# Score banks taken by head, two banks for the other products, and a new order inside a slot, in the second layer of a two-layer transformer kernel

## The chip, the cores and the metric

The kernel runs on one core of one Trainium2 chip. The metric is the device time of one execution in microseconds (us). Before the change, three executions took 1187.07, 1187.39 and 1190.44 us; the median, 1187.39 us, is the number to compare with. All arithmetic is in 32-bit floats.

## The reference

Input `x` is 4 sequences of 512 rows of 128; the context is 4 sequences of 154 rows of 96. Two layers follow each other, each with a layer norm ahead of self-attention, cross-attention to the context, and an MLP, and a residual around each. The first layer has 16 heads of 8, the second 16 heads of 64:

```
def _L1_xattn_ref(x, context, ...):
    def _attn(xq, xc, Wq, Wk, Wv, Wo, bo):
        q, k, v = (xq @ Wq), (xc @ Wk), (xc @ Wv)       # reshaped to 16 heads of 64
        scores = jnp.einsum('bnhd,bshd->bhns', q, k) * 64 ** (-0.5)
        attn = jax.nn.softmax(scores, axis=-1)
        out = jnp.einsum('bhns,bshd->bnhd', attn, v).reshape(B, N, 1024)
        return out @ Wo + bo
    x = _attn(_ln(x, g1, b1), _ln(x, g1, b1), Wq1, Wk1, Wv1, Wo1, bo1) + x
    x = _attn(_ln(x, g2, b2), context, Wq2, Wk2, Wv2, Wo2, bo2) + x
    x = _geglu_ff(_ln(x, g3, b3), Wp, bp, Wf, bf) + x   # a * gelu(gate), 512 wide
```

The change is in the second layer's attention alone.

## The kernel before

All engines follow one timetable, worked out when the program is built. It has 431 steps `g`; each engine walks through `for g in range(LAST)` and at each step issues what its loop names, in that order, with semaphores between engines. An engine never passes over a waiting instruction, so the order in the loop body is the order on the engine.

The second layer's attention is 192 slots, one per step from `g = START[FIRST_1] = 220` on. A slot `n` is one tile of 128 queries for two heads (self-attention, 512 keys) or for four heads (cross-attention, 154 keys). Eight runs follow each other: self, self, context, self, self, context, context, context. A self run has 32 slots (8 units of 4 tiles), a context run 16. The three places where a self run hands over to a context run or back lie at slots 64, 80 and 144.

A slot goes through four stages.

- PE: `scores(n)` puts two heads' scores into two banks of PSUM (`ps_a`).
- DVE: `maxima(n)`, one reduction over both banks, gives the negated row maxima.
- ACT: `exps(n)`, the exponents into `p` in SBUF. Then DVE: `normalise(n)` divides by the row sums.
- PE: `prob_transposes(n)` into the two banks `ps_b`, ACT: `copy_transposed(n)`, and PE: `values`, which runs for a whole unit later (in self runs two tiles of keys at a time, in every second slot).

Stages are offset by slots: at step `g` ACT does the exponents of slot `g - LAG_E` (1), DVE normalises `g - LAG_N` (2), PE transposes `g - LAG_T` (3) and ACT copies `g - LAG_C` (3). Scores have the four banks of `ps_a` in two pairs, `2 * (n % 2) + e` for head `e`, and `scores(n)` waits for all exponents of slot `n - 2` (`pe.wait_ge(exp_ready, n - 1)`).

Everything else on PE is a job: the products that make queries, keys and values (`q`, `k`, `v`), the output projections (`y`), transposes after a norm (`ln`), and the MLP (`gate`, `lin`, `out`). A job is placed at half step `x = 2 g` or `2 g + 1`. Up to slot 0 jobs go in turn to `ps_g` and to bank 3 of the scores; in the second layer all but the last MLP's go to `ps_g` alone. `product(job)` waits until the job before it in the same bank has been read out (`BEFORE[job]`). In self runs `q`, `k`, `v` stand at slots 0, 1 and 2 of a unit. `taker(job)` says which engine reads a job out: ACT `q`, `v`, `ln`; DVE `k`, `y`, `gate`, `lin`, `out`. A GELU of ACT over four `gate` results stands in `GELUS`, after the exponents, copies and evictions of its step; it needs two table loads, its own and the exponential's again.

`jobs_first(g)` decides whether the jobs of a slot stand ahead of its transposes (self runs, after the first slots) or behind them. At the program's end the last `lin` job fills bank 3 of the `BANK` numbering, and the last `out` job, which reads its result, goes to `ps_g`.

## Time and profile before

| | |
|---|---|
| Median of three executions | 1187.39 us |
| The profiled execution | 1187.85 us, span 1186.1 us |
| PE busy | 1120.5 us (94%) |
| PE weight loads busy | 577.5 us (49%) |
| DVE busy | 839.4 us (71%) |
| ACT busy | 784.3 us (66%) |
| Chain that ended last | PE 83%, DVE 7%, ACT 5%, issue 2% |

The second layer's attention runs from about 397 us to 1145 us. PE's records of matmuls include the time in the pipeline, so its busy share says little; when one group of matmuls starts and when the next one does is the safer reading. "Issue" is time that the profile can put down to no wait.

### The profile page before, as it was taken

Reading aid. Unit: us, or ns where it says so; the run is one execution under the profiler, and the core shown is the slowest. Engines: PE = TensorE matmul, PEld = TensorE weight load, DVE = VectorE, ACT = ScalarE, POOL = GpSimd, SP = SyncE. Lnnn points to the kernel's source line nnn. Section 1 sums busy time; section 2 is a strip of 40 time slices with the busy share of each in tenths; the row PEclk is TensorE's granted clock in tenths of the full one; section 3 lists DMA queues with packets and bytes.
Section 4 is the critical chain, followed back from the end, with each engine's and each line's share of the span. In section 5 each row is a group of like instructions: output and inputs, shape, how many; then the busy total and the mean of one; then the engine's idle time right before and its main releaser. Section 6 shows DMA issues by size and latency. Waiting matters only on the chain.

```text
span 1186.1 us, 20011 instructions
## 1 busy us (share of the span) xinstructions
PE 1120.5 (94%) x7168; PEld 577.5 (49%) x7168; DVE 839.4 (71%) x1818; ACT 784.3 (66%) x1778; POOL 105.0 (9%) x171
## 2 busy tenths in 40 slices
PE   4899999999998999999999999989999999999897
PEld 1334343445454454554554564435455456555454
DVE  4898989856664487666576877766657767887763
ACT  3277777687666676677577757765766785676661
POOL 6110111111122010000000000000000000000000
PEclk8599999999999999999999999999999999999999
DMA  3412231313310000000000000000000000000000
GB/s 104 98 43 54 60 74 42 86 24 88 78 31 3 1 2 1 1 1 1 1 1 1 1 1 1 1 1 9 2 1 1 1 1 1 1 1 1 1 9 19
DMA packets 17481, 25.10 MB, mean 21 GB/s; under 512 B 5352, under 2 KB 9448, under 8 KB 17000
## 3 DMA queue, kind: packets, MB, share of 16 engines
q1 hardware_dynamic: 15912, 22.00, 7.2%
q0 software_dynamic: 1472, 1.82, 0.6%
q8 instruction: 59, 0.97, 0.3%
q14 instruction: 38, 0.31, 0.1%
HBM read 7.72 MB, written 1.05 MB: 7 GB/s over the span
## 4 chain that ended last, share of the span: by engine, by line
PE 83%; DVE 7%; ACT 5%; issue 2%; POOL 1%; DMA 1%; SPq 0%; ACTq 0%; DVEq 0%; POOLq 0%
PE ps_a L1019 14%; PE ps_o L1063 10%; PE ps_g L796 8%; PE ps_o L995 7%; PE ps_b L1033 6%; PE ps_a L974 4%; PE ps_o L1067 4%; PE ps_b L949 4%; PE ps_g L806 3%; PE ps_g L829 3%; PE ps_g L906 3%; PE ps_b L1042 2%; PE ps_g L928 2%; DVE neg L1424 2%; PE ps_a L949 2%
## 5 line engine op out<-in xcount | busy, mean ns | idle before, releaser
L1435 DVE TENSOR_REDUCE neg_max<-ps_a 128x2 f32<-128x1024 f32 (+1 forms) x192 | 207.3, 1080 | 103.7 <-PE ps_a L1019 103.5
L1139 ACT ACTIVATE p_t<-ps_a 128x512 f32<-128x512 f32 (+1 forms) x384 | 207.8, 593 | 92.8 <-PE ps_a L974 90.3
L1184 ACT ACTIVATE p_t<-ps_b 128x512 f32<-128x512 f32 x320 | 177.8, 602 | 86.3 <-PE ps_b L1033 41.3
L1019 PE MATMUL ps_a<-k,q 64*128 64x512 f32 (+1 forms) x1024 | 197.0, 481 | 2.4 <-ACT p L1163 2.4
L1163 ACT ACTIVATE p<-ps_a,neg_max 128x512 f32<-128x512 f32 x256 | 175.2, 702 | 2.7 <-DVE neg_max L1435 2.3
L1033 PE MATMUL ps_b<-ident_r,p_r 128*128 128x128 f32 x1024 | 129.6, 271 | 0.1
L1033 PEld LDWEIGHTS ps_b<-ident_r,p_r 128*128 128x128 f32 x1024 | 98.7, 141 | 60.7 <-issue 56.6
L1019 PEld LDWEIGHTS ps_a<-k,q 64*128 64x128 f32 x1024 | 75.8, 187 | 100.9 <-issue 83.8
L1063 PE MATMUL ps_o<-p_t,v 128*64 128x512 f32 x512 | 124.1, 606 | 0.0
L1424 DVE TENSOR_REDUCE neg<-ps_b 128x1 f32<-128x512 f32 x171 | 112.3, 684 | 13.7 <-PE ps_b L949 12.0
L1446 DVE TENSOR_SCALAR p<-p,r_sum 128x512 f32<-128x512 f32 x256 | 117.5, 501 | 4.5
L796 PE MATMUL ps_g<-h_t,w 128*128 128x512 f32 x208 | 116.7, 643 | 1.6 <-DVE q_parts L1378 1.2
L949 PE MATMUL ps_b<-k,q 64*128 64x512 f32 (+1 forms) x341 | 104.0, 424 | 7.9 <-DMA k<-k_parts 5.5
L974 PE MATMUL ps_a<-q,k 64*128 64x512 f32 x384 | 101.4, 432 | 2.3 <-DMA q<-few_rows 1.6
L741 POOL TENSOR_TENSOR rstd<-var_eps,minus_half 128x4 f32<-128x4 f32 x24 | 25.0, 1043 | 781.8 <-DVE var_eps L1398 781.8
L1166 ACT ACTIVATE p<-ps_a,neg_max 128x154 f32<-128x154 f32 x256 | 79.0, 402 | 21.0 <-DVE neg_max L1435 20.8
L995 PE MATMUL ps_o<-p_t,v_own 128*32 128x256 f32 x1024 | 83.9, 400 | 1.8 <-issue 1.0
L949 PEld LDWEIGHTS ps_b<-k,q 64*128 64x128 f32 x341 | 48.0, 193 | 64.2 <-issue 45.2
L1202 ACT ACTIVATE q<-ps_g 128x512 f32<-128x512 f32 x64 | 38.7, 604 | 55.3 <-PE ps_g L796 55.1
L1209 ACT ACTIVATE v<-ps_g 128x512 f32<-128x512 f32 x48 | 28.7, 598 | 65.9 <-PE ps_g L806 62.8
L949 PE MATMUL ps_a<-k,q 64*128 64x512 f32 (+1 forms) x171 | 64.8, 419 | 2.7 <-DVE neg L1424 2.7
L1067 PE MATMUL ps_o<-p_t,v 128*128 128x512 f32 x128 | 65.6, 598 | 0.0
(163 smaller groups left out, 1493.2 us busy)
## 6 DMA issues: line engine op xcount, KB each, us to landing
q<-q_parts SPq DMA_DIRECT2D x128, 64.0 KB, 2.1
k<-k_parts SPq DMA_DIRECT2D x64, 64.0 KB, 2.1
w<-wimg_dram SPq DMA_DIRECT2D x2, 1024.0 KB, 5.4
k<-k_parts SPq DMA_DIRECT2D x64, 19.2 KB, 1.8
w<-wimg_dram SPq DMA_DIRECT2D x1, 1088.0 KB, 5.3
xs<-x_dram POOLq DMA_DIRECT2D x4, 256.0 KB, 4.2
out_dram<-xs SPq DMA_DIRECT2D x4, 256.0 KB, 2.2
w<-wimg_dram SPq DMA_DIRECT2D x1, 960.0 KB, 5.2
```

What stands on the lines that cost most here:

```text
L796: return pe.matmul(bank[:, 0:nk], W(f"w{kind}{a}", col, col + 128, rows), src[:, 0:nk], start=True, stop=True)
L949: last = pe.matmul(bank_max(n)[:, nk * v:nk * v + nk], q0[r % 2][64 * e:64 * e + 64, 2 * g4 + pp, 128 * t:128 * t + 128], k0[r % 2][64 * e ...
L974: pe.matmul(ps_a[:, bank_exp(r, n), :], k0[r % 2][64 * e:64 * e + 64, 2 * g4 + pp, 128 * kt:128 * kt + 128], q0[r % 2][64 * e:64 * e + 64, ...
L995: last = pe.matmul(ps_o[32 * j:32 * j + 32, cols], v0[a][:, q % 2, kt, col:col + 32], p_t[:, n % NPT, j, cols], start=gi == 0 and kt == 0 ...
L1019: last = pe.matmul(ps_a[:, 2 * (n % 2) + e, nk * pp:nk * pp + nk], q1[64 * e:64 * e + 64, par, pp, 128 * i:128 * i + 128], k1[64 * e:64 * ...
L1033: last = pe.transpose(ps_b[:, e, 128 * kt:128 * kt + 128].bitcast(F32R), p_r[:, n % NP, e, 128 * kt:128 * kt + 128], ident_r[:])
L1063: last = pe.matmul(ps_o[row:row + 64, :], v1[:, at % NV, kt, row:row + 64], p_t[:, 2 * par + e, kt, :], start=kt == 0, stop=kt == QT - 1)
L1139: act.activation(p_t[0:kn, m % NPT, 2 * pp + e, :], ps_a[0:kn, bank_exp(r, n), :], ACT.Exp).then_inc(exp0_done[e], 1)
L1163: last = act.activation(part, bank, ACT.Exp, bias=minus_max, scale=1.0, accum_out=row_sum[:, n % NR, e, 0:1])
L1184: act.activation(p_t[:, 2 * par + half, :, cols], ps_b[:, half, :].rearrange("k (n q) -> k n q", n=4), ACT.Copy).then_inc(pt_copied, 1)
L1424: dve.tensor_reduce(neg0[:, m % 2, u, e, pp:pp + 1], bank_max(n), AX.X, ALU.max, negate=True).then_inc(max0_done[e], 1)
L1435: dve.tensor_reduce(neg_max[:, n % NR, :, 0:np_], ps_a[:, banks, 0:np_ * nk].rearrange("q e (p k) -> q e p k", p=np_), AX.X, ALU.max, nega ...
```

## The change

Scores go by head through three banks in turn, 0, 1 and 3 (`SCORE_BANKS`), in the order of `HEAD_ORDER`; bank 2 of `ps_a` (number 3 in `BANK`) and `ps_g` take the jobs in turn for the rest of the program. DVE reduces each head by itself and ACT's exponents signal each head by itself. `LAG_E` becomes 0: ACT does the exponents of a slot in the same step as its scores. `scores(n)` waits for the first head's exponents of slot `n - 1`. In self runs PE does transposes, scores, values, jobs, and ACT does the copy ahead of the exponents. There `q` and `k` stand together in slot 1 of a unit and `v` in slot 3.

```diff
+SCORE_BANKS = [(0, 1), (0, 3), (1, 3)]
+HEAD_ORDER = [(0, 1), (1, 0), (0, 1)]
-LAG_E, LAG_N, LAG_T, LAG_C = 1, 2, 3, 3
+LAG_E, LAG_N, LAG_T, LAG_C = 0, 2, 3, 3
...
+                if is_own(r):
+                    for y, job in ([(x + 2, job) for job in first_jobs(u + 1)] if u + 1 < units(r) else []) + [
+                            (x + 6, ("v", r, u))]:
...
-TURNS = [_job for _x, _job in JOBS if T0[NQ] < _x // 2 < START[FIRST_1]]
-for _n, _job in enumerate(TURNS):
-    BANK[_job] = 3 * (_n % 2)
+for _n, _job in enumerate(_job for _x, _job in JOBS if T0[NQ] < _x // 2):
+    if not (_job[0] in ("gate", "lin") and _job[1:3] in LATE):
+        BANK[_job] = 3 * (_n % 2)
...
     def scores(r, u, i, n):
-                if n >= 2:
-                    pe.wait_ge(exp_ready, n - 1)
+                if n >= 1:
+                    pe.wait_ge(exp_ready, 2 * n - 1)
-                        last = pe.matmul(ps_a[:, 2 * (n % 2) + e, nk * pp:nk * pp + nk],
+                        last = pe.matmul(ps_a[:, SCORE_BANKS[n % 3][e], nk * pp:nk * pp + nk],
...
     PE, in each step:
+                if own_slot(g):
+                    if slot_at(g - LAG_T):
+                        r, _, _, n = slot_at(g - LAG_T)
+                        prob_transposes(r, n)
+                    scores(*slot_at(g))
                 (values of self runs)
-                if slot_at(g):
-                    scores(*slot_at(g))
-                if jobs_first(g): (jobs)
-                (transposes)
-                if not jobs_first(g): (jobs)
+                if not own_slot(g): (scores, then transposes)
+                (jobs)
...
     ACT, in each step:
+                if own_slot(g): (copy_transposed, then exps)
+                else: (exps, then copy_transposed)
+                evict(2 * g)
...
     exps:
-                act.wait_ge(max_ready, n + 1)
-                for e in range(2):
+                for v, e in enumerate(HEAD_ORDER[n % 3]):
+                    act.wait_ge(max_ready, 2 * n + v + 1)
...
-                last.then_inc(exp_ready, 1)
+                    last.then_inc(exp_ready, 1)
...
     maxima:
-                dve.tensor_reduce(neg_max[:, n % NR, :, 0:np_], ...)   # both banks at once
+                for e in HEAD_ORDER[n % 3]:
+                    dve.tensor_reduce(neg_max[:, n % NR, e, 0:np_], ...)
```

On PE, in a unit of a self run, the order before is the following (L1019 scores, L796 a `q` or `k` product, L806 the four `v` products, L1033 transposes, L1063 values).

```order
L1019 MATMUL ps_a<-k_63,q_62 128x512 [waits exp_ready,taken_by_dve,taken_by_act]
L1019 MATMUL ps_a<-k_63,q_62 128x512
L796 MATMUL ps_g<-h_t,w 128x512 [waits taken_by_act]
L1033 MATMUL ps_b<-ident_r,p_r 128x128 [waits pt_copied,probs_ready]
L1033 MATMUL ps_b<-ident_r,p_r 128x128 x3
L1033 MATMUL ps_b<-ident_r,p_r 128x128 [waits pt_copied]
L1033 MATMUL ps_b<-ident_r,p_r 128x128 x3
L1019 MATMUL ps_a<-k_63,q_62 128x512 [waits exp_ready]
L1019 MATMUL ps_a<-k_63,q_62 128x512
L796 MATMUL ps_g<-h_t,w 128x512 [waits taken_by_act]
```

Now the same stretch reads so (L1029 scores, L1073 values, L1043 transposes, L808 the `q` and `k` products):

```order
L1029 MATMUL ps_a<-k_63,q_62 128x512 [waits exp_ready,taken_by_dve,taken_by_act]
L1029 MATMUL ps_a<-k_63,q_62 128x512
L1073 MATMUL ps_o<-p_t,v_64 64x512 [waits o_copied,taken_by_act,pt_copied]
L1073 MATMUL ps_o<-p_t,v_64 64x512 x3
L1043 MATMUL ps_b<-ident_r,p_r 128x128 [waits pt_copied,probs_ready]
L1043 MATMUL ps_b<-ident_r,p_r 128x128 x3
L1043 MATMUL ps_b<-ident_r,p_r 128x128 [waits pt_copied]
L1043 MATMUL ps_b<-ident_r,p_r 128x128 x3
L1029 MATMUL ps_a<-k_63,q_62 128x512 [waits exp_ready]
L1029 MATMUL ps_a<-k_63,q_62 128x512
L808 MATMUL ps_g<-h_t,w 128x512 [waits taken_by_act,taken_by_dve]
L808 MATMUL ps_a<-h_t,w 128x512 [waits taken_by_act]
```

The values have moved from the start of a slot to behind its scores, and `q` and `k` stand side by side, in two banks.

On ACT, in a context run, before (L1166 exponents, L1184 and L1187 the two copies of transposed probabilities, L1202 a `q` result, L1209 a `v` result):

```order
L1202 ACTIVATE q_62<-ps_g 128x512 [waits scores_ready,gen_filled]
L1166 ACTIVATE p<-ps_a,neg_max 128x154 [waits pt_filled,max_ready]
L1166 ACTIVATE p<-ps_a,neg_max 128x154 x3
L1184 ACTIVATE p_t<-ps_b 128x4x128 [waits pt_filled]
L1187 ACTIVATE p_t<-ps_b 128x128 [waits pt_filled]
```

And now (L1178 exponents, L1196 and L1199 the copies, L1214 a `q` result):

```order
L1178 ACTIVATE p<-ps_a,neg_max 128x154 [waits max_ready,pt_filled]
L1178 ACTIVATE p<-ps_a,neg_max 128x154
L1178 ACTIVATE p<-ps_a,neg_max 128x154 [waits max_ready]
L1178 ACTIVATE p<-ps_a,neg_max 128x154
L1196 ACTIVATE p_t<-ps_b 128x4x128 [waits pt_filled]
L1199 ACTIVATE p_t<-ps_b 128x128 [waits pt_filled]
L1214 ACTIVATE q_62<-ps_g 128x512 [waits scores_ready,gen_filled]
```

The sequence reads the same, but the exponents are now those of the scores that PE has just made, where they were those of the slot before, and they wait twice.

The end of the program on PE, before (L928 the last `lin` products, L829 the last `out` product, in four parts, one for each `lin` result):

```order
L928 MATMUL ps_a<-h_t,w 128x512 [waits taken_by_act,exp_ready] x4
L829 MATMUL ps_g<-w,hidden 128x128 [waits taken_by_dve]
L829 MATMUL ps_g<-w,hidden 128x128 x3
L829 MATMUL ps_g<-w,hidden 128x128 [waits taken_by_dve]
L829 MATMUL ps_g<-w,hidden 128x128 x3
```

And now (L940 `lin`, L841 `out`):

```order
L940 MATMUL ps_a<-h_t,w 128x512 [waits taken_by_act,exp_ready] x4
L841 MATMUL ps_a<-w,hidden 128x128 [waits taken_by_dve]
L841 MATMUL ps_a<-w,hidden 128x128 x3
L841 MATMUL ps_a<-w,hidden 128x128 [waits taken_by_dve]
L841 MATMUL ps_a<-w,hidden 128x128 x3
```

The last `out` has moved into a bank of `ps_a`, the one that the last `lin` filled.

## Rows read from the trace of the kernel before

**Rows 1.** The page: the clock granted to PE, in tenths, in 40 slices of the span.
```profile
PEclk8599999999999999999999999999999999999999
```

**Rows 2.** The chain in a self run's unit: start, length (us), engine, tile, line.
```profile
600.17 1.06 PE ps_g L796 x2
601.22 0.64 PE ps_b L1033 x8
...
604.62 1.87 PE ps_o L1063 x8
...
607.54 1.09 PE ps_g L806 x8
...
609.28 1.06 PE ps_a L1019 x4
610.34 0.81 PE ps_b L1033 x8
```

**Rows 3.** The chain: eight adjacent products near the end of the program.
```profile
1172.28 6.87 PE ps_a L928 x16
```

**Rows 4.** PE's waits after 397 us: who waited for whom, us, times, longest.
```profile
PE ps_g L928 <- ACT q L1202: 3.7, 1, 3.7
...
PE ps_g L829 <- ACT hidden L1271: 2.5, 1, 2.5
PE ps_a L1019 <- ACT p L1163: 2.4, 1, 2.4
PE ps_g L928 <- DVE k L1352: 2.4, 3, 0.8
PE ps_g L829 <- ACT v L1209: 2.3, 1, 2.3
...
PE ps_g L900 <- DVE k L1352: 0.8, 1, 0.8
...
PE ps_g L829 <- ACT q L1202: 0.7, 1, 0.7
```

**Rows 5.** One head's reduction by DVE, in the first layer: ns min/median/max.
```profile
L1424 DVE TENSOR_REDUCE neg<-ps_b x171: 673/681/693, 23.8 to 235.1; 128x1 f32<-128x512 f32 x171
```

**Rows 6.** Timeline around a GELU in a self run: start, us, instruction.
```profile
787.80 1.13 PE L1019 MATMUL ps_a<-k,q 64*128 64x512 f32 x4
...
788.86 1.28 ACT L1271 ACT_TABLE_LOAD   x1
...
793.38 0.69 ACT L1163 ACTIVATE p<-ps_a,neg_max 128x512 f32<-128x512 f32 x1
793.96 0.19 ACT L1163 ACTIVATION_READ_ACCUMULATOR p<-ps_a,neg_max 128x1 f32 x1
```

**Rows 7.** Timeline of a short slot in a context run, idle time before in brackets.
```profile
675.07 0.56 PEld L1019 LDWEIGHTS ps_a<-k,q 64*128 64x128 f32 x8 [0.81 <-ACT p L1166]
...
675.91 0.80 DVE L1435 TENSOR_REDUCE neg_max<-ps_a 128x4 f32<-128x616 f32 x1 [0.60 <-PE ps_a L1019]
...
676.37 0.60 ACT L1184 ACTIVATE p_t<-ps_b 128x512 f32<-128x512 f32 x1 [1.29 <-PE ps_b L1042]
676.87 0.27 ACT L1187 ACTIVATE p_t<-ps_b 128x128 f32<-128x128 f32 x1
676.94 0.56 PEld L1019 LDWEIGHTS ps_a<-k,q 64*128 64x128 f32 x8 [0.16 <-issue]
...
677.02 1.23 ACT L1166 ACTIVATE p<-ps_a,neg_max 128x154 f32<-128x154 f32 x4
```

**Rows 8.** DVE's timeline where the first context run ends.
```profile
714.24 0.79 DVE L1435 TENSOR_REDUCE neg_max<-ps_a 128x4 f32<-128x616 f32 x1
```

**Rows 9.** PE's chain where the first context run ends.
```profile
713.90 1.06 PE ps_a L1019 x4
```

**Rows 10.** Timeline, the end of the program.
```profile
1176.62 3.33 DVE L1292 SCALAR_TENSOR_TENSOR hidden<-ps_a,w,hidden 128x512 f32<-128x512 f32 x4 [3.60 <-PE ps_a L928]
...
1178.99 3.73 PE L829 MATMUL ps_g<-w,hidden 128*128 128x128 f32 x32
```

More of the change, by code:

```diff
@@ L346 @@
 LAST_EARLY = [_job for _job in EARLY if BANK[_job]][-1]
-LAST_TURN = TURNS[-1] if BANK[TURNS[-1]] else TURNS[-2]
 INDEX, TAKEN, BEFORE, HI_INDEX = {}, {}, {}, {}
@@ L440, in copy_at, with own_slot @@
     return None
-def jobs_first(g):
-    return bool(slot_at(g)) and is_own(slot_at(g)[0]) and g - START[FIRST_1] >= 8 and not any(
-        0 <= g - START[r] < 8 and not is_own(r - 1) for r in range(FIRST_1 + 1, len(RUNS)))
+def own_slot(g):
+    return bool(slot_at(g)) and is_own(slot_at(g)[0])
 def events_at(table, g):
@@ L861, in product @@
                         pe.wait_ge(exp0_done[e], first_step0(NQ))
-                if BANK[job] and job[1] == 5 and kind in ("gate", "lin"):
-                    pe.wait_ge(exp_ready, first_slot(len(RUNS)))
+                if kind in ("gate", "lin") and job[1:3] in LATE:
+                    pe.wait_ge(exp_ready, 2 * first_slot(len(RUNS)))
                 if kind == "ln":
```

49 lines of the change are left out of this document (25 added, 24 removed).

## The prediction

> **What bounds the kernel now.** I read the page first, for PE's clock. From the fourth slice on it is at nine tenths or full [rows 1], so PE's work is priced at full speed. Then the chain of waits, from 397 us on. In a self run it is PE from one end to the other: a unit is scores 1.06, a `q` product with transposes 1.06 + 0.64, values 1.87, the `v` products 1.09, transposes between two 64-row groups 0.81, back to back [rows 2]. The reader is to see that no other engine stands between these pieces. In 192 slots PE is the limit, and what it can win is its waits, and what a switch between kinds of matmuls costs. Third the list of PE's waits [rows 4], and last the timeline at three kinds of places: a GELU, a short context slot, a slot where DVE is late [rows 6 to 9]. The first layer is not touched.
>
> The times below are against the profiled execution, 1187.85 us; the median of the runs is 0.46 less.
>
> **What goes.** (a) One bank for all jobs makes PE wait for the eviction of the job just before. Three waits of `gate` for `k` (2.4), one of `back` for `k` (0.8) and one of `out` for `q` (0.7) are of that kind, 3.9 in all [rows 4]. With two banks each looks at the job before the last, which was taken a slot earlier, so the 3.9 goes. A handful of waits of 0.2 to 0.4 go with them, which I put at 1.0. What is late next there is the transposes' own input, normalised a slot earlier.
>
> (b) `q` and `k` side by side. Before, a unit has `q` with transposes, `k` with transposes, `v` with transposes, and transposes alone: 1.70 + 1.70 + 1.73 + 0.81 = 5.94 [rows 2]. Now it has `q`, `k` and transposes, `v` and transposes, and twice transposes alone. Eight adjacent products take 6.87, 0.86 each [rows 3], so that is 1.70 + 0.86 + 1.73 + 0.81 + 0.81 = 5.91. The other groups (scores, values) and the number of switches between 64-row, 64-column and full products, ten in a unit, stay. The gain is 0.03 in each of 28 units, 0.9; bounds 0 and 28 times 0.10 (1.06 less 0.86, halved for the pipeline's overlap), 2.8. That the second product has no exposed load is from rows 3. The Trainium skill says otherwise (TensorE: Matmul & The Clock Gate, Part 3, The mechanism): a weight load overlaps matmuls in flight only where the row group differs, and here it doesn't. By that rule `k` would cost as much as before and the gain would be 0, the forecast 0.9 higher; I go by the row.
>
> (c) The GELUs. Four fall into the second layer, and PE's four longest waits are theirs: 3.7, 2.5, 2.4, 2.3, 10.9 in all [rows 4]. Two of these, 3.7 and 2.3, are waits for `ps_g`, whose eviction stood behind the GELU; those sources go. What comes instead: ACT reaches the GELU only after the exponents of the same slot. In rows 6 the table load starts at 788.86, 0.07 before the scores of that slot end (788.93). With `LAG_E` 0 there come first the reduction of one head, 0.68 [rows 5], two exponents of about 0.7 each [rows 6] and the eviction of `v`, about 0.5 (a 128x512 copy of ACT is 0.60, of which the next overlaps 0.1 [rows 7]), with 0.1 of hand-overs: the load starts 2.7 after the scores. From there to the next exponent it is 4.52 (788.86 to 793.38), plus two such copies, 1.0, which now stand ahead of it, plus 0.77 until the first head is through (793.38 to 794.15 [rows 6]). So the scores after next start 9.0 after these scores. PE has until then `v` and transposes 1.73, scores 1.06, values 1.87, a job 0.9 and transposes 0.81 [rows 2], 6.4. So a wait of 2.5 stays, as big as the 2.4 before. I take 2.5 for all of (c), for the 3.7 and 2.3 in part and for one of three stretches at half clock that follow such waits; bounds a loss of 4 (each wait 1 longer) and a gain of 9.
>
> Gains: 3.9 + 1.0 + 0.9 + 2.5 = 8.3.
>
> **What comes.** The scores of slot n + 1 now need the first head's exponents of slot n. In a self run: 0.12 from PE's next group until DVE starts (in rows 7 the reduction starts 0.84 after the scores do, of which 0.72 is PE's), 0.68 [rows 5], 0.77 [rows 6], and 0.04 for each of two hand-overs, 1.65 in all. PE has between two scores values and transposes (1.87 + 0.81), or `q`, `k` and transposes (2.5), or `v` and transposes: 1.09 + 0.65, 1.73 [rows 2]. All cover 1.65, the last by 0.08. Were an exponent late, scores and all that is queued behind them on PE would be late, since PE has no slack here. So self runs cost nothing but for three slots without job or values: 0.9 for one (transposes alone, 0.8) and 0.3 for two, 1.5.
>
> (d) Short context slots. From scores to scores 675.07 to 676.94, 1.87 [rows 7]. New chain: 0.84 to the reduction (675.91), one head 0.48 (it lies between 0.40, half of the 0.80 for both, and 0.68 for 512 elements [rows 5, 7]; I take it near the lower end), 0.04, two exponents 0.64 (half of the 1.23 and the pipeline's end), 0.05: 2.05, so 0.18 of wait. Then the transposes need `ps_b`, which ACT now copies behind this slot's exponents: they begin 1.36 after the scores, take 1.23, the copies 0.77 (676.37 to 677.14) [rows 7], 3.4 in all, and PE wants to transpose at 1.87 + 0.72 = 2.59. The slot loses 0.8. Three others at an entry, of 2.1 to 2.5, lose 0.2, 0.75 and 1.0 by the same sum. 2.8 for an entry, 5.6 for two. In before the copies had ended, since the exponents ahead of them were those of a slot earlier. If ACT kept ahead it would be 0.
>
> (e) Where DVE is late. At the first context run's end DVE starts a reduction at 714.24 that belongs to the scores one slot back; PE has gone on to the next scores at 713.90 [rows 8, 9]. A norm's instructions stand in between. Before, this cost nothing, as two slots of scores were ahead. Now the scores of 713.90 wait for 714.24 + 0.48 + 0.04 + 0.64 + 0.05 = 715.45, 1.55 late, plus 0.3 for the split reductions; and the transposes ahead of them wait for the copies, 0.8 more and their own 0.55 behind. 3.2 there; the same place in the next context run, where transposes follow, 2.3. 5.5.
>
> (f) Lesser lateness of that kind in the last three context runs (a `gate`, `lin` or statistics eviction ahead of the reduction): ten slots by 0.3 to 0.9, about 5 summed; each wait lets DVE catch up, so I take half, 2.5, bounds 0 and 5.
>
> (g) The end. The last `out` now goes to the bank of the last `lin`, so it starts when that is read out: DVE ends at 1176.62 + 3.33 = 1179.95, `out` started at 1178.99 [rows 10]. Nothing hides it: 1.0.
>
> Losses: 1.5 + 5.6 + 5.5 + 2.5 + 1.0 = 16.1. Sum: 1187.85 + 16.1 - 8.3 = 1195.65, as a median 1195.2.
>
> **Rivals.**
> *The waits of PE on job banks decide* (faster). If PE's four GELU waits shrink to half with their half clock (9 instead of 2.5) and ACT reaches the copies in time (d 2, e 3, f 0), it is gains of 14.8 against losses of 7.5, 1180.1, and up to 1183.8 on the way there. For it: the longest waits are all for ACT, two of them for `ps_g` [rows 4]. Against: 2.5 of wait is left at a GELU by the sum above.
> *Gains and losses cancel* (no change). Losses fall to 8.1 if (e) and (f) together are nothing, because DVE, once PE waits for it, catches up before it counts: 1187.2.
> *The self runs' loop does not close* (slower still). The cover of the `v` slot is 0.08. If a semaphore or the extra instructions cost 0.25 more, 28 slots lose 0.17 each, and the chain of 2.5 us slots some more: 5 on top, 1200. It decides from a loop of 1.73 on. Against it: the same hand-overs are read off the rows.
> *The banks aren't used as said.* Only `ps_b` and the score order would matter; the order of the instructions speaks against it, and I give it nothing.
>
> **How the numbers follow.** Forecast slower through context slots: 0.47, its own range 1191 to 1200. Loop in self runs: 0.10. Cancel: 0.16. Faster: 0.27. About 0.3%, 3.6 us, is what can be told from no change. Slower by more than that: 0.47 and 0.10 less the low edge of the first, 0.03, so 0.54. Same: 0.16 and that edge, 0.19. Faster 0.27. The range of 8 in 10 reaches down through the case of no change to the end of the faster rival and up to the loop's case: 1180.5 to 1202.
>
> **What would show it.** For (a): no PE wait for `k` or `q` of L1352, L1202 kind. (b): the chain with `q`, `k` pieces of 1.9 and self units of 13.9 as before. (c): four waits of 2 to 3. (d), (e): PE idle ahead of scores and of context transposes, released by ACT, in 650 to 715 and 960 to 1082, and context runs longer by 3 to 6 each. (g): `out` 1.0 later than the last `lin`'s product. Wrong it would be if the context runs keep their 58 us, or if the units of self runs exceed 14.

## The result and the profile after

The changed kernel took 1198.37 us (median of four runs, 1195.54 to 1200.86) against 1187.23 for the kernel before beside it: a ratio of 1.0077, interval 1.0055 to 1.0099. A second series (experiment e5) gave 1195.65 against 1188.36, 1.0065, interval 1.0045 to 1.0084. It is slower by 7 to 11 us. The forecast was 1195.2, slower by 7.8.

The page of the changed kernel, profiled in an execution of 1200.86 us, the longest of its four: span, busy time of the engines, and the clock granted to PE in 40 slices, which answers to [rows 1].

```profile
span 1199.1 us, 20203 instructions
...
PE 1124.9 (94%) x7168; PEld 586.3 (49%) x7168; DVE 858.8 (72%) x2010; ACT 783.7 (65%) x1778; POOL 104.6 (9%) x171
...
PEclk8589999899999999999999999989999999999899
...
PE 80%; DVE 9%; ACT 7%; issue 3%; POOL 1%; SPq 0%; DMA 0%; ACTq 0%; DVEq 0%; POOLq 0%
```

The busy shares have hardly moved. What has moved is the chain that ended last: PE 80% where it was 83%, DVE and ACT 16% where they were 12%. DVE has 192 more instructions, since each of 192 slots now reduces its two heads apart, and 19 us more of busy time. The clock has nines at more places than one.

PE's waits in the second layer of the changed kernel (who waited for whom: us in total, times, longest). They answer to [rows 4].

```profile
PE ps_b L1052 <- ACT p_t L1199: 12.2, 22, 2.1
PE ps_a L1029 <- ACT p L1178: 5.5, 8, 2.4
PE ps_g L841 <- ACT hidden L1285: 3.7, 2, 2.3
PE ps_a L1029 <- ACT p L1175: 3.2, 5, 1.6
PE ps_g L780 <- DVE xn L1421: 2.5, 1, 2.5
PE ps_b L1052 <- ACT p_t L1196: 1.7, 2, 0.8
PE ps_g L923 <- DVE y_t L1511: 0.9, 1, 0.9
PE ps_a L841 <- DVE hidden L1306: 0.8, 1, 0.8
PE ps_b L1043 <- ACT p_t L1196: 0.8, 1, 0.8
```

The reader is to see which kinds are gone and which have come. No job waits any more for the eviction of a `k`, `q` or `v`. In their place PE's transposes of context slots (L1052) wait for ACT's copies out of `ps_b`, 12.2 us in 22 small pieces, and scores (L1029) wait for exponents (L1178 of context slots, L1175 of self slots), 8.7 us. The 2.5 and the 0.9 stand in both kernels.

To see where the time goes, I took from each trace the start of every slot's scores, counted from slot 0's, and subtracted the same of before. Minus is earlier than before. Slots 0 to 63 and 80 to 143 are self runs, 64 to 79 and 144 to 191 context runs. e5 is the second execution of the changed kernel; the others are told below.

| up to slot | changed | e5, again | e9 | e1 | e2 | e12 | e8 |
|---|---|---|---|---|---|---|---|
| 63 | -9.0 | -10.7 | -9.0 | -9.1 | -10.7 | -10.7 | -1.8 |
| 72 | -6.4 | -8.1 | -7.9 | -6.8 | -7.7 | -8.4 | 0.4 |
| 79 | -6.4 | -8.0 | -7.4 | -7.3 | -8.1 | -9.1 | 0.9 |
| 84 | -1.4 | -3.1 | -4.4 | -5.5 | -4.9 | -8.9 | 1.9 |
| 143 | -3.9 | -5.5 | -9.7 | -9.3 | -10.3 | -11.9 | 1.8 |
| 152 | -1.3 | -2.9 | -8.7 | -6.7 | -7.4 | -7.7 | 4.0 |
| 164 | 0.7 | -1.0 | -6.7 | -6.0 | -7.0 | -7.1 | 5.3 |
| 180 | 3.2 | 1.5 | -4.7 | -6.2 | -7.4 | -7.2 | 6.0 |
| 191 | 7.1 | 5.1 | -2.8 | -6.5 | -9.0 | -7.6 | 9.0 |
| end of the span | 9.3 | 7.7 | -1.0 | -7.0 | -8.2 | -9.2 | 8.6 |

The changed kernel gains 9 to 11 us in the first 64 slots, all self runs, and gives them back in the context runs: 6.5 in the first one with its end (slots 64 to 84) and 12.9 from slot 144 to the end of the span. The first context run takes 63.6 us from slot 64 to 80 where it was 58.0. The first layer, whose instructions stand as before, took 3.7 us more in the profiled execution (slot 0 at 400.69 us instead of 397.00) and 0.25 more in e5 (397.25). That part isn't of the change. The first 64 slots of e5, 10.4 us shorter, hold the same matmuls as before's. Some later borders do not, because the order inside a slot has changed. At slots 63 and 143 the changed kernel has done the transposes (0.81) and not yet the `v` products (1.09), where before had it the other way, so a stretch from there is shown 0.28 too long. At slot 80 it has done five context transposes more than before (0.72), at slot 84 eight transposes more (0.81). The 6.5 above is 7.3 less this 0.81, and of the 5.6 from slot 64 to 80, 4.9 are the change's. In e1 and e12, which have the order of self runs everywhere, 1.00 is to be taken off a stretch from 63 to 72 or from 143 to 152, and 0.09 off the one from 79 to 84.

### The profile page after: what moved, and what is told of

It reads as the page before. It is cut to its first block, busy times and chain, and to the rows that moved or that the text cites. A ratio compares the mean times of both kernels' runs of the same rounds, so it can differ in the third digit from the quotient of the medians.

```text
span 1199.1 us, 20203 instructions
## 1 busy us (share of the span) xinstructions
PE 1124.9 (94%) x7168; PEld 586.3 (49%) x7168; DVE 858.8 (72%) x2010; ACT 783.7 (65%) x1778; POOL 104.6 (9%) x171
## 4 chain that ended last, share of the span: by engine, by line
PE 80%; DVE 9%; ACT 7%; issue 3%; POOL 1%; SPq 0%; DMA 0%; ACTq 0%; DVEq 0%; POOLq 0%
PE ps_a L1029 13%; PE ps_o L1073 10%; PE ps_o L1007 8%; PE ps_b L1043 7%; PE ps_a L986 4%; PE ps_b L961 4%; PE ps_g L808 4%; PE ps_a L808 4%; PE ps_o L1077 4%; DVE neg L1438 2%; PE ps_a L961 2%; PE ps_a L940 2%; PE ps_b L1052 2%; PE ps_g L841 2%; PE ps_g L818 2%
## 5 line engine op out<-in xcount | busy, mean ns | idle before, releaser
L1449 DVE TENSOR_REDUCE neg_max<-ps_a 128x1 f32<-128x512 f32 (+1 forms) x384 | 219.8, 614 | 70.1 <-PE ps_a L1029 69.1
L1175 ACT ACTIVATE p<-ps_a,neg_max 128x512 f32<-128x512 f32 x256 | 173.8, 684 | 102.5 <-DVE neg_max L1449 102.2
L1029 PE MATMUL ps_a<-k,q 64*128 64x512 f32 (+1 forms) x1024 | 197.2, 482 | 9.7 <-ACT p L1178 5.5
L1196 ACT ACTIVATE p_t<-ps_b 128x512 f32<-128x512 f32 x320 | 178.8, 606 | 33.6 <-PE ps_b L1043 31.0
L1178 ACT ACTIVATE p<-ps_a,neg_max 128x154 f32<-128x154 f32 x256 | 78.8, 394 | 104.0 <-DVE neg_max L1449 91.5
L1043 PE MATMUL ps_b<-ident_r,p_r 128*128 128x128 f32 x1024 | 127.6, 269 | 0.9 <-ACT p_t L1196 0.8
L1073 PE MATMUL ps_o<-p_t,v 128*64 128x512 f32 x512 | 124.0, 605 | 0.0
L1043 PEld LDWEIGHTS ps_b<-ident_r,p_r 128*128 128x128 f32 x1024 | 99.1, 142 | 48.9 <-issue 47.3
L1029 PEld LDWEIGHTS ps_a<-k,q 64*128 64x128 f32 x1024 | 75.5, 186 | 57.2 <-ACT p L1178 24.0
L1073 PEld LDWEIGHTS ps_o<-p_t,v 128*64 128x64 f32 x512 | 31.0, 136 | 83.8 <-issue 77.5
L808 PE MATMUL ps_g<-h_t,w 128*128 128x512 f32 x118 | 66.0, 642 | 1.2 <-DVE q_parts L1392 1.2
L1438 DVE TENSOR_REDUCE neg<-ps_a 128x1 f32<-128x512 f32 x85 | 58.1, 684 | 7.4 <-PE ps_a L961 7.0
```

The source lines that it names most:

```text
L808: return pe.matmul(bank[:, 0:nk], W(f"w{kind}{a}", col, col + 128, rows), src[:, 0:nk], start=True, stop=True)
L1029: last = pe.matmul(ps_a[:, SCORE_BANKS[n % 3][e], nk * pp:nk * pp + nk], q1[64 * e:64 * e + 64, par, pp, 128 * i:128 * i + 128], k1[64 * e ...
L1043: last = pe.transpose(ps_b[:, e, 128 * kt:128 * kt + 128].bitcast(F32R), p_r[:, n % NP, e, 128 * kt:128 * kt + 128], ident_r[:])
L1073: last = pe.matmul(ps_o[row:row + 64, :], v1[:, at % NV, kt, row:row + 64], p_t[:, 2 * par + e, kt, :], start=kt == 0, stop=kt == QT - 1)
L1175: last = act.activation(part, bank, ACT.Exp, bias=minus_max, scale=1.0, accum_out=row_sum[:, n % NR, e, 0:1])
L1196: act.activation(p_t[:, 2 * par + half, :, cols], ps_b[:, half, :].rearrange("k (n q) -> k n q", n=4), ACT.Copy).then_inc(pt_copied, 1)
```

## The experiments

Each kernel was timed beside the kernel before on the same chip, so ratios are compared. Medians of the kernel before were 1187.2 to 1189.9 us in the four series.

### e1: context slots in the order of self runs

```diff
 PE, in each step:
-                if own_slot(g):
+                if slot_at(g):
                     (transposes, then scores; ahead of the values)
-                if not own_slot(g):
-                    if slot_at(g):
-                        scores(*slot_at(g))
 ACT, in each step:
-                if own_slot(g):
+                if slot_at(g):
                     (copy_transposed, then exps)
```

> The changed kernel, with the slots of the context runs in the order that self runs have: PE does the transposes ahead of the scores, ACT the copies ahead of the exponents. Theory (d of the prediction: in the changed kernel the transposes of a context slot wait for copies that ACT does only behind this slot's exponents; its trace has 12.2 us of such waits on 22 transposes, and an entry of a context run costs 2.3 us): these waits go, each of the two entries wins about 2, the places where DVE is late win 1 to 2 each, and the time falls by 4 to 8 us against the changed kernel, to 1190 to 1194. Rival (the waits are only shifted: copies ahead of the exponents push the exponents back by 0.8 us, and the next scores need them): the waits go over to the scores, and the time stays within 2 us of 1198 or rises.

Measured: 1183.73 us, ratio 0.9947 (0.9925 to 0.9969). Against the changed kernel that is 14 to 15 us less by the ratios, far more than the 4 to 8 of the theory, and it beats the kernel before. Its waits of PE:

```profile
PE ps_a L1029 <- ACT p L1176: 5.0, 8, 1.3
PE ps_g L841 <- ACT hidden L1283: 3.7, 2, 2.3
PE ps_a L1029 <- ACT p L1173: 3.7, 7, 1.5
PE ps_b L1052 <- DVE p L1470: 2.8, 4, 0.8
```

The 12.2 us for the copies' last instruction are gone, and 2.8 of waits for DVE's normalised input came. Waits of scores are 8.7 as before. So the rival, that the waits move over to the scores, is out. But the theory had the places wrong in size. With the borders set right, the two entries (slots 63 to 72 and 143 to 152) cost 1.3 and 1.6 here and 2.3 each in the changed kernel, so they win 1.0 and 0.7 and not 2 each. Most of the gain came at the context run's end (79 to 84: 1.8 instead of 4.1), at slots 152 to 164 (0.6 instead of 2.0) and from 164 on (-0.5 instead of 6.4 or 6.1). Part of it is the clock: behind slot 0 this trace has three stretches at half clock where e5 has six, which is 4.8 of the 14.6 us between the two (what one costs is told behind e5). The edit moves PE's order and ACT's together, so it doesn't tell which of the two wins; e9 moves ACT's alone.

### e2: maxima ahead of normalising in context slots

```diff
 DVE, in each step:
+                if slot_at(g) and not own_slot(g):
+                    (maxima of this slot)
                 if slot_at(g - LAG_N):
                     (normalise)
-                if slot_at(g):
+                if own_slot(g):
                     (maxima of this slot)
```

> The changed kernel; in context slots DVE reduces the maxima of the slot ahead of normalising the slot two back. Theory (e, f of the prediction: in the context runs the scores of the next slot wait because DVE reaches the reduction late): the places where DVE is late shrink, 3 us less over slots 79 to 82, 1 to 2 less over slots 158 to 161, and 1 to 3 less over the last three context runs; sum 4 to 7 less than the changed kernel. Rival (what is late there is not the order inside DVE but the norm's instructions, which stand at the same place as before): under 1.5 us less, or more where the transposes now wait for the normalising.

Measured: 1181.79 us, ratio 0.9921 (0.9888 to 0.9954), 17 to 18.5 us under the changed kernel by the ratios, and 14 under e5 up to slot 191 of the traces. Its largest waits of PE:

```profile
PE ps_b L1052 <- DVE p L1472: 7.3, 10, 1.8
...
PE ps_a L1029 <- ACT p L1175: 3.4, 6, 1.6
PE ps_a L1029 <- ACT p L1178: 2.6, 4, 2.0
```

Transposes' waits for copies fell from 12.2 to 0.5 and scores' from 5.5 to 2.6, while 7.3 of waits for the normalising came: 7 less in all. Slots 158 to 164, 164 to 180 and 184 to 191 took 0.9, -0.4 and -0.4 us more than before, where the changed kernel took 2.4, 2.5 and 1.9; that is the order of DVE. Nearly all of the rest of the 14 is clock: between slot 0 and slot 191 the trace has one stretch at half clock where e5 has five, 6.4 us by the cost told behind e5.

### e3: the GELU ahead of the exponents

```diff
 ACT, in each step:
+                (GELUs of this step)
                 if own_slot(g):
                     (copy_transposed, exps)
                 ...
                 evict(2 * g)
-                (GELUs of this step)
```

> The changed kernel; ACT does each GELU ahead of the copies, exponents and evictions of its step, where the changed kernel does it behind them. Theory (c of the prediction: in the changed kernel ACT begins a GELU 2.7 us after the slot's scores, and scores two slots on wait for it): ACT begins it while DVE is still reducing, PE's longest waits shrink from 2 to 3.7 us to about 1.5 each, so 2 to 4 us less in all, and stretches at half clock behind them (6.8 us long at 796 and 1114 us in the changed kernel's trace) get shorter by one step of 3.4 us. Rival (the wait is set by the length of the two table loads and the GELU, 4.5 us, wherever it stands): the sum of PE's waits there stays, within 1 us.

Measured: 1195.18 us, ratio 1.0051 (1.0031 to 1.0070), not told apart from the changed kernel. The four waits at GELUs were 2.33, 1.38, 1.55 and 2.36 in the changed kernel, 7.6 in all. Here they are 2.2, 1.7, 1.7 and 3.2, 8.7. The rival stands, and a little more: the place of the GELU among ACT's work of a slot doesn't decide what PE waits, and the scores now wait for it where the `out` job did. The two rows are the fourth GELU in the changed kernel and here, PE's timeline, with the wait ahead of the scores in brackets.

```profile
1112.83 0.80 PE L1029 MATMUL ps_a<-k,q 64*128 64x154 f32 x8 [2.36 <-ACT p L1178]
```

```profile
1103.79 1.40 PE L1029 MATMUL ps_a<-k,q 64*128 64x154 f32 x8 [3.22 <-ACT p L1178]
```

### e4: queries and keys apart, and the last `out` in `ps_g`

```diff
+_places = {x for x, _ in JOBS}
+JOBS = [(x + 1 if job[0] == "k" and job[1] >= FIRST_1 and job[2] > 0 and is_own(job[1]) and x % 2 and x + 1 not in _places
+         else x, job) for x, job in JOBS]
...
+BANK["out", 5, LATE[1][1], 1] = 0
```

> The changed kernel with two edits at far places. First, in self runs the keys' product stands a slot after the queries', so that the two are no longer side by side (both banks, and all other jobs, as they are). By the prediction's step b a self unit then takes 0.03 us more (0.9 in all); by the skill's rule (TensorE: Matmul & The Clock Gate, Part 3, The mechanism) no difference; the upper bound was 0.1 for a unit. The units' lengths in the trace tell it to 0.01 us. Second, the last out product goes back to the bank ps_g. By step g the stretch from the last lin product to the last out product is 1.0 us shorter than in the changed kernel; the rival is that it waits for the same element-by-element product of DVE anyway, and no time is won.

Measured: 1201.30 us, ratio 1.0093 (1.0057 to 1.0129). Self units take 14.52 us where the changed kernel's take 13.97 and before's 13.92, so none of the three expectations held: parted, the keys cost 0.55 a unit. The timeline of one slot shows why. DVE's and PE's rows of e4:

```profile
935.08 0.69 DVE L1370 COPY k<-ps_g 128x512 f32<-128x512 f32 x1 [1.63 <-PE ps_g L812]
...
935.69 0.68 DVE L1510 COPY o_t<-ps_o 128x512 f32<-128x512 f32 x1
936.29 0.15 DVE L1460 RECIPROCAL r_sum<-row_sum 128x2 f32<-128x2 f32 x1
936.48 0.88 DVE L1464 TENSOR_SCALAR p<-p,r_sum 128x512 f32<-128x512 f32 x2
...
937.27 1.28 DVE L1453 TENSOR_REDUCE neg_max<-ps_a 128x1 f32<-128x512 f32 x2
...
938.97 0.70 PE L1033 MATMUL ps_a<-k,q 64*128 64x512 f32 x2 [0.52 <-ACT p L1179]
```

The keys' eviction (L1370), a copy of the outputs and the normalising stand in one row ahead of the reduction of the slot with the `v` products, whose cover is the shortest of a unit. The reduction starts 1.67 after the scores (935.60) instead of 1.18, and the next scores wait 0.52. Beside the queries, the keys are read out a slot earlier, under the longest cover. So this run prices the place on DVE's queue; what adjacency alone is worth, it doesn't show.

The other edit held. From the first of the last `lin` products to DVE's last subtraction it is 1185.46 to 1196.11, 10.65, as before (10.64); in the changed kernel 1184.02 to 1195.77, 11.75. The end of the changed kernel, PE and DVE, answers to [rows 10]:

```profile
1188.51 3.33 DVE L1306 SCALAR_TENSOR_TENSOR hidden<-ps_a,w,hidden 128x512 f32<-128x512 f32 x4 [3.60 <-PE ps_a L940]
```

```profile
1184.02 7.03 PE L940 MATMUL ps_a<-h_t,w 128*128 128x512 f32 x16
1191.89 3.84 PE L841 MATMUL ps_a<-w,hidden 128*128 128x128 f32 x32 [0.84 <-DVE hidden L1306]
```

### e5: the changed kernel again

No edit.

> The changed kernel, unchanged, a second profiled execution beside a new series of the kernel before. It tells what of the 11 us between the two kernels is of the change and what is of one execution: in the first profile of the changed kernel slot 0 of the second layer began 3.7 us later than before, though the first layer's instructions are the same, and 13 stretches of 3.4 us ran at the half clock, where before had 7. Theory (the change costs 8 to 11 us through PE's waits and the half clock behind them): the waits of PE come again to 0.1 us, the stretches at 714, 796 and 1114 us too, and the ratio of medians is 1.006 to 1.010. Rival (the clock's stretches are chance): the waits come again, the stretches in other places or fewer, slot 0 at 397 to 398 us, and a ratio of 1.003 to 1.006.

Measured: 1195.65 us, ratio 1.0065 (1.0045 to 1.0084). Both theories were right in part. PE's waits came again to 0.1 us (12.2, 5.5, 3.7, 3.1, 2.5, 1.7). Slot 0 began at 397.25 and nine stretches of 3.4 us ran at half clock between 100 us and the last microseconds instead of thirteen (one of 6.8 counts as two), three of them before slot 0 and six behind. The stretch at 714.5 us came again behind the same wait, at 709.6, and the one of 6.8 at 796.4, at 791.5; the one at 1114 had 3.4 instead of 6.8. The first four slots tell what one stretch of 3.4 us costs when PE has work: the changed kernel's first execution had one at 410.7, e5 had none there, and slot 4 began 0.33 later than before in the one and 1.31 earlier in the other, a difference of 1.6. In the other runs with the changed kernel's order in these slots slot 4 began 0.2 to 0.3 later with such a stretch (e1, e3, e7, e9) and 1.3 earlier without one (e2, e6, e12). Windows of the changed kernel around two of them (stretch, its length, busy times, then PEclk, the granted clock):

```profile
709.00:714.00 5.00, 2.42 (x21) 1.58 (x18) 4.80 (x12) 3.00 (x10) 1.27 (x1) 1.00 0.00 0
714.60:717.80 3.20, 3.20 (x7) 0.92 (x5) 1.39 (x3) 1.17 (x4) 0.00 (x0) 0.50 0.02 5
796.60:803.00 6.40, 5.80 (x10) 2.12 (x11) 1.29 (x2) 4.13 (x11) 0.00 (x0) 0.50 0.00 0
```

PE was busy 2.42 of the 5 us ahead of the second row (it waited 2.07 for the copies), and then the clock stood at 0.50 of its full 2.4 GHz while PE was busy throughout. The Trainium skill (TensorE: Matmul & The Clock Gate, Part 1, What's actually happening) says that the slow state is the default, that activity releases it, and that the number of slow matmuls varies between runs of one kernel. The traces agree: a wait of 2.07 stands just ahead of the fall, and two executions had thirteen and nine stretches. A wait alone doesn't settle it: e9 has the same wait, 2.06 at 709.2, and no stretch behind it.

### e6: the norm of the first context run five slots later

```diff
-            ready[a + 1, q] = norm(PHASE_OF[a] + 1, q, joins[PHASE_OF[a], q])
+            later = 5 if (PHASE_OF[a] + 1, q) == (4, 1) else 0
+            ready[a + 1, q] = norm(PHASE_OF[a] + 1, q, joins[PHASE_OF[a], q] + later)
```

> The changed kernel; one norm of the second layer (its statistics, variance and application on DVE), which falls into the last four slots of the first context run, stands five slots later, in the self run behind it. Theory (e of the prediction: DVE is late at the context run's end because the norm's instructions stand there, and scores of slot 80 wait for it): the 4.8 us that slots 79 to 82 of the changed kernel take more than before fall to under 1.5, with no wait of 2.1 us of the transposes at 714 us. Rival (what is late is DVE's own work of normalising and reducing in slots of 2.5 to 3 us): 3 us or more of the 4.8 stay.

Measured: 1192.19 us, ratio 1.0032 (1.0016 to 1.0047), so 4 to 5 us less than the changed kernel. The wait of 2.1 for copies is gone from the list, whose longest is now 1.2:

```profile
PE ps_b L1053 <- ACT p_t L1200: 10.9, 21, 1.2
```

Slots 79 to 84 now take 2.2 more than before instead of 4.9, of which 0.8 in both is the border at slot 84. Up to slot 88, where the moved norm's transposes are in too, it is 1.0 instead of 3.1, so 2.1 less. But 1.6 of this 2.1 is the stretch at half clock, which the changed kernel has at this place and e6 has not; it leaves 0.5 for the norm itself. Against e9, which keeps the norm and has no such stretch either, e6 is only 0.25 less there. The result is between the two expectations: the norm makes the long wait, and most of what is left without the half clock is something else; DVE's own work in slots of 2.5 to 3 us is a guess that fits.

### e7 and e12: the parts that won, together

e7 is e1's edit and e4's `out`. e12 has e6's norm besides (which had taken 2.7 of the 4.8 at slots 79 to 82, not the 3.2 that e12's text starts from).

> The changed kernel with context slots in the order of self runs and with the last out product in ps_g, both of which won by themselves: the first about 15 us in medians against the changed kernel, the second 1.1 us between the last lin product and the last subtraction. Theory (the two are apart in time and add up): 1182 to 1183 us, 0.994 of before or less. Rival (differences in the clock's stretches made much of the first one's gain): 1186 to 1189 us.

Measured: 1181.26 us, ratio 0.9942 (0.9922 to 0.9962). It isn't told apart from e1 alone (0.9947), as 1.1 us is a thousandth.

> The fastest so far (context slots in the order of self runs, last out product in ps_g, ratio 0.9942) with the norm of the first context run five slots later, which took 3.2 us of the 4.8 at slots 79 to 82 out of the changed kernel. Theory (with the transposes first these slots still lose 1.9 us, from 79 to 84, of which most is the norm's): 1 to 1.7 us less than the fastest so far, a ratio of 0.992 to 0.994. Rival (the order of context slots has already taken what the norm cost): no difference, within 0.5 us in the slots' times.

Measured: 1179.64 us, ratio 0.9917 (0.9898 to 0.9936). In the traces slots 79 to 84 take 0.2 more than before, 1.9 more in e1 and in e7, and up to slot 88, where the norm's transposes are in, it is 1.1 less than in e1. No trace of the three has a half-clock stretch there. So with the transposes first the norm is the larger part of the place's loss, and the theory held in the slots; the ratio came just under its range. By its median this is the fastest kernel of the study, faster than the kernel before by 0.6 to 1.0%; with e2 (0.9921) it can't be ranked.

### e8: the kernel before, with maxima first

e2's edit of DVE, in the kernel before.

> The kernel before (four banks of scores in pairs, exponents a slot later), in whose context slots DVE reduces ahead of normalising, the edit that took 7 us of PE's waits out of the changed kernel. Theory (DVE's order counts only where the next scores wait for this slot's exponents): PE does not wait in context slots before, so nothing is won, 0 to 1 us either way, or up to 2 lost where transposes come to wait for the normalising. Rival (the order is a gain of its own that has nothing to do with the change): 4 us or more won here as well.

Measured: 1199.71 us, ratio 1.0090 (1.0067 to 1.0114): 11 us slower, a miss for both. Its largest wait of PE:

```profile
PE ps_b L1042 <- DVE p L1458: 7.5, 12, 1.2
```

No wait of this kind stood in [rows 4]. It is the 7.3 that the same edit brings in e2. In the kernel before nothing stands against it, as no scores wait for a slot's own maxima; in the changed kernel 17 are won with it. So DVE's lateness costs only where the next scores wait for this slot's exponents, as the theory says, but the price on the other side is 7, not 2. The trace's slots are 9.0 later by slot 191.

### e9: copies between the two heads' exponents

```diff
 exps(r, u, i, n, between=None):
                 for v, e in enumerate(HEAD_ORDER[n % 3]):
+                    if v == 1 and between:
+                        copy_transposed(*between)
                     act.wait_ge(max_ready, 2 * n + v + 1)
```

> The changed kernel; in context slots ACT does the copies of transposed probabilities between the exponents of the first and of the second head, where the changed kernel does them behind both. PE's and DVE's order are as they are. Theory (d of the prediction: the transposes wait for copies that stand behind exponents): the copies end earlier by two exponents, 0.64 us, so that of the 12.2 us of these waits (22, nearly all of 0.3 to 0.6) 8 or more go, and the time falls by 5 to 9 us against the changed kernel's 1.0065 to 1.0077, to a ratio of 0.999 to 1.003. Rival (DVE's lateness makes both the exponents and the copies late, and the order on ACT moves the wait only): the waits of scores on ACT grow by what the others lose, and 3 us or less are won.

Measured: 1188.82 us, ratio 0.9996 (0.9978 to 1.0014), 8 to 10 us less than the changed kernel, inside the expected ratios. Two rows of its list:

```profile
PE ps_a L1029 <- ACT p L1180: 7.6, 11, 2.9
...
PE ps_b L1052 <- ACT p_t L1201: 2.7, 2, 2.1
```

Waits for the copies fell from 12.2 to 2.7, those of scores grew from 5.5 to 7.6. Here only ACT's order in context slots differs from the changed kernel, and the two entries fell by 1.5 each, from 2.3 to 0.8 with the border taken off (slots 63 to 72 and 143 to 152 in the table). The place at slots 79 to 84 still costs 3.0, or 2.2 without its border, and still has the wait of 2.1: it needs DVE. This is the run that ties the small context waits to the copies behind the exponents.

### e10: all jobs in one bank

```diff
-        BANK[_job] = 3 * (_n % 2)
+        BANK[_job] = 3 * (_n % 2) if _x // 2 < START[FIRST_1] else 0
```

> The changed kernel with all jobs of the second layer in ps_g, as before the change, and all else as changed. Theory (a and b of the prediction: the second bank takes away waits for evictions, and makes room for the keys' product beside the queries'): each of 28 units of self runs now waits with its keys' product for the eviction of the queries', 0.6 us for ACT's copy and 0.5 for the product's own end, less what it overlaps, 0.7 to 1.1 a unit, and the waits for evictions of before come back, 4 to 5 us; 25 to 35 us slower than the changed kernel. Rival (PE's wait there lies in time that it would wait anyway for the exponents): under 10 us slower.

Measured: 1340.44 us, ratio 1.1268 (1.1237 to 1.1299), some 142 us slower than the changed kernel, some five times the expectation. The largest waits of PE:

```profile
PE ps_g L808 <- ACT q L1214: 46.9, 31, 1.8
PE ps_g L940 <- ACT q L1214: 10.4, 4, 4.9
...
PE ps_g L827 <- ACT v L1221: 8.7, 4, 2.5
```

I had priced the eviction itself, 0.7 to 1.1. A wait is 1.5 in the mean (46.9 by 31), since with `LAG_E` 0 ACT evicts only behind the exponents of the slot in hand; so does each job behind a `v`. Behind slot 0 all of PE's waits over 0.15 us come to 135 where the changed kernel has 31, and 19 stretches run at half clock instead of six or seven. Two banks are not a gain on top of the new order: without them the new order can't be had.

### e11: scores wait for both heads

```diff
-                    pe.wait_ge(exp_ready, 2 * n - 1)
+                    pe.wait_ge(exp_ready, 2 * n)
```

> The changed kernel, whose scores now wait for both heads' exponents of the slot before instead of the first's. Theory (the loop from scores over maxima and exponents to the next scores is 1.84 us in a self slot, read from the one slot of a unit where its cover of 1.72 falls short by 0.12): it grows by an exponent of 512, 0.68 to 0.73, to 2.55; the slot with the v products loses 0.7 more, those with 2.5 to 2.7 of cover up to 0.1, about 0.8 in each of 28 units, 22, and tight context slots some 0.3 to 0.6 each, 5 to 12; 27 to 34 us slower than the changed kernel. Rival (the loop is shorter, and the 0.12 comes from something else, such as a change of matmul shape): self units stay under 14.3 us, and under 12 us are lost.

Measured: 1219.22 us (two runs), ratio 1.0250 (1.0217 to 1.0283), 21 to 22 us slower than the changed kernel, short of the 27 to 34 expected. Its largest wait of PE, 3.2 in the changed kernel:

```profile
PE ps_a L1029 <- ACT p L1175: 23.9, 31, 2.2
```

Self units are 14.65, 0.68 longer: 0.6 in the slot with the `v` products, whose wait is now 0.70, and little in the others. In 28 units that is 19, and the context runs lost next to nothing. The rival (units under 14.3) is out: the loop does set that slot.

## Why the prediction was right, and where it was not

The direction, the kind of slot that loses and the total were right. By the trace of e5, whose first layer ran like before's, the span is 7.9 longer (1193.97 against 1186.05), and the forecast was 7.8. But both sums were too small by some 5 us, and that the errors cancel is luck: in e5, with the border at slot 84 set right, the stretches that won against before sum to 12.2 (slots 0 to 64, 84 to 144, 152 to 158), where the forecast's 8.3 less 1.5 is 6.8, and those that lost to 19.8, where the forecast has 14.6.

**(a) Waits for evictions, 3.9 and 1.0.** Right: none of the sources of [rows 4] with `k`, `q` or `v` is left. e10 shows that the bank was also the condition for everything else.

**(b) Queries and keys side by side, 0.9.** The pair came as worked out. The changed kernel's queries' and keys' row in a unit, PE's timeline:

```profile
927.42 1.12 PE L808 MATMUL ps_a<-h_t,w 128*128 128x512 f32 x2
928.38 1.02 PE L808 MATMUL ps_g<-h_t,w 128*128 128x512 f32 x2
928.84 1.21 PE L1043 MATMUL ps_b<-ident_r,p_r 128*128 128x128 f32 x8
929.98 1.13 PE L1029 MATMUL ps_a<-k,q 64*128 64x512 f32 x4
```

From the first product to the transposes 1.42, to the scores 2.56, which is the 1.70 + 0.86 of the forecast. So a second product has no exposed load to speak of, the row and not the rule that the prediction set against it (the Trainium skill, TensorE: Matmul & The Clock Gate, Part 3, The mechanism). Yet the unit is 13.97 and not 13.89: it has 0.1 of wait in the slot with `v`. What the forecast did not have is the other side, which e4 showed: the keys' eviction must stand where DVE has time, and apart it costs 0.55 a unit.

**The self run's loop, 1.65, closes under 1.73.** This step failed by a little. The slot with `v` in the changed kernel:

```profile
934.77 1.16 PE L818 MATMUL ps_a<-w,h_t 128*128 128x128 f32 x8
934.89 1.29 DVE L1449 TENSOR_REDUCE neg_max<-ps_a 128x1 f32<-128x512 f32 x2 [0.18 <-PE ps_a L1029]
935.67 0.69 ACT L1175 ACTIVATE p<-ps_a,neg_max 128x512 f32<-128x512 f32 x1 [1.05 <-DVE neg_max L1449]
...
936.26 0.19 ACT L1175 ACTIVATION_READ_ACCUMULATOR p<-ps_a,neg_max 128x1 f32 x1
...
936.60 0.70 PE L1029 MATMUL ps_a<-k,q 64*128 64x512 f32 x2
```

From `v` to the next scores it is 1.83: 0.12 to the reduction as in the forecast, 0.78 from there to the exponents (forecast 0.68 and a hand-over of 0.04) and 0.93 until the scores start (forecast 0.77 and 0.04). The read-out of the row sum starts 0.59 after the exponent does and takes 0.19, and the scores start 0.15 behind its end, so it is part of what frees the bank. So each of 28 units loses 0.1, some 3 us, of which the shorter products give back half (13.92 to 13.97). The rival with the loop had 0.17 a unit and a price of 5; it came at half. The 1.5 for three slots without job or values was right in size: their scores wait 0.30, 0.71 and 0.30 (slots 62, 110 and 142), 1.3.

**(c) GELUs, 2.5.** The waits are 7.6 and a new one of 0.8 for a copy, where they were 10.9 in [rows 4]: 2.5 less. But they are not four of 2.5: the second is 1.4, and the third is 1.6 right behind the 0.8 for the copy. The clock did more: the first 64 slots of e5 have no stretch at half clock, before has two (408.8 and 480.5), worth 3.2 by the 1.6 above, where the forecast had counted one. The one at 408.8 goes by chance: of ten executions with the new order five have its like (the first, e1, e3, e7, e9) and five have none (e2, e4, e5, e6, e12). Listed waits of PE in these slots fell from 7.7 to 4.3, 3.4. That leaves 3.8 of the 10.4. PE's matmuls fall into 215 groups of one kind there instead of 233, as a slot's two jobs now stand side by side, not only `q` and `k`, and gaps under 0.2 us went; how the 3.8 divides between these wasn't tested.

**(d) Entries of context runs, 5.6.** Right in cause for the larger part, by e9, and a little too large: it came at 4.6, 2.3 for each entry (slots 64 to 72 and 144 to 152, which hold the same matmuls in both kernels). Of this 3.1 hangs on the copies' place behind the exponents; that the rest is the scores' own loop was not tested. The wait of 0.83 and that of 0.45 in the changed kernel's first entry:

```profile
661.44 0.50 PE L1052 MATMUL ps_b<-ident_r,p_r 128*128 128x128 f32 x4 [0.83 <-ACT p_t L1196]
...
666.17 1.23 ACT L1178 ACTIVATE p<-ps_a,neg_max 128x154 f32<-128x154 f32 x4 [0.50 <-PE ps_b L1056]
...
667.27 0.61 ACT L1196 ACTIVATE p_t<-ps_b 128x512 f32<-128x512 f32 x1
...
667.75 0.30 ACT L1199 ACTIVATE p_t<-ps_b 128x128 f32<-128x128 f32 x1
...
668.20 0.51 PE L1052 MATMUL ps_b<-ident_r,p_r 128*128 128x128 f32 x4 [0.45 <-ACT p_t L1199]
```

ACT goes from the exponents of the slot in hand straight into the copies of earlier probabilities, and PE's next transposes start when the second copy is out.

**(e) DVE late, 3.2 and 2.3.** Slots 79 to 84 cost 4.9, of which 0.8 is the border and 1.6 the half-clock stretch behind the wait; 2.5 remain for the forecast's 3.2, and 2.2 in e9, which has no stretch there. Slots 158 to 164 cost 2.4 for 2.3. That the norm makes the long wait is shown by e6; its own share of the time is 0.5 there and 1.1 between e1 and e12, so the rest of the place's loss is not explained by it. DVE's and PE's rows of the place:

```profile
711.27 0.85 DVE L1449 TENSOR_REDUCE neg_max<-ps_a 128x2 f32<-128x308 f32 x2
...
711.83 1.23 ACT L1178 ACTIVATE p<-ps_a,neg_max 128x154 f32<-128x154 f32 x4 [2.00 <-DVE neg_max L1449]
...
713.86 0.50 PE L1052 MATMUL ps_b<-ident_r,p_r 128*128 128x128 f32 x4 [2.07 <-ACT p_t L1199]
...
714.37 1.99 PE L1029 MATMUL ps_a<-k,q 64*128 64x512 f32 x4
```

The scores of this slot had begun at 708.67, and their reduction only 2.6 later. PE then waits 2.07, and the scores behind take 1.99 instead of 1.13, as the clock has fallen.

**(f) Lesser lateness, 2.5.** This term was mis-sized. Slots 164 to 180 cost 2.5, slots 184 to 191 1.9 in the first execution and 3.2 in e5 (with a stretch at half clock), and behind slot 191, where the last transposes wait 1.17 for the copies, it is 1.1 besides (g): 5.5, above the upper bound of 5. The half that I took for DVE catching up isn't there: e2, which changes only DVE's order in these slots, brings them to about nothing.

**(g) The last `out`, 1.0.** 1.1 by the rows under e4, and shown by undoing it.

**The half clock** had no term among the losses. Behind slot 0 before has four stretches, e5 six and the first execution seven. In e5 two of them, behind the late place at 709.6 and at 1146.5, make 3.2 of what the losses were short, and (f) 3.0; (d) and (e), each smaller than forecast, take 1.6 of it back. The stretches are partly chance, as e9 has the same wait at 709 and none behind it.

**The other rivals.** The faster one needed (d), (e) and (f) at 2, 3 and 0 and no change needed (e) and (f) together at nothing, because DVE catches up once PE waits; they came at 4.6, 4.9 and 5.5.

**The signs named.** No wait for `k` or `q`: held. Pieces of 1.9 for the products: 1.4 and the pipeline's end. Self units of 13.9: 13.97. Four waits of 2 to 3 at GELUs: two of them, and a third in two pieces. PE idle ahead of transposes, released by ACT, in the context runs: held. Context runs longer by 3 to 6 each: 5.6 for the first (4.9 without the border), 3.9 and 2.7 for the next two, and 4.1 for the last up to slot 191.

What stays open: whether the stretch of 6.8 us at half clock behind the third GELU (6.8 in four executions of kernels with the new order, 3.4 in five, none in e2, e4 and e9) is bound to the new order or falls as it falls in each execution. The runs don't tell.

## What to carry to other kernels

To free a buffer by letting a stage run in the same step as its producer puts the whole loop, producer, reduction and reader, on the path: price the loop against the shortest piece of work that covers it, once for each kind of slot, with everything that stands in the queues of the two helper engines ahead of the loop's instructions. Then look at those queues again, since an order that was free before isn't any more: here one change of order on ACT and PE, or one on DVE, turned 0.7% slower into 0.5 to 0.8% faster, while the same order of DVE made the kernel before 0.9% slower. And when a second buffer and a new order come together, ask of each whether it can stand alone.

## What was unexpected of the hardware

A stretch at half clock costs 1.6 us of PE's time, and their number differs between executions of one kernel: 13 and 9 outside the last microseconds for the changed kernel, of which six and three were in the first layer, whose length differed by 3.4 us (400.69 and 397.25 to slot 0). A single profile of this kernel is therefore no better than 3 to 4 us in its total, though waits of PE repeat to 0.1 us. A wait of 2.06 to 2.07 at the same place was followed by such a stretch in two executions of the changed kernel and by none in e9. An exponent with a row sum holds its bank for its read-out too: 0.93 from its start to the next scores for 0.69 of its own.
